# Third stage's forward transform as two products of 64 columns each in place of one of 128

**Profile.** One profiled execution on the slowest core, in us unless ns is written; L12 is line 12 of the kernel. 1 busy time (PEld: TensorE's weight loads), 2 busy tenths in 40 slices (PEclk: granted clock), 3 DMA queues, 4 the chain that ended last, 5 costly groups with the idle time before them and its releaser, 6 DMA issues.

```text
span 766.1 us, 17721 instructions; the slowest of 8 cores (759.8 to 766.1 us)
## 1 busy us (share of the span) xinstructions
PE 706.7 (92%) x7013; PEld 631.5 (82%) x7013; DVE 544.9 (71%) x1338; ACT 439.3 (57%) x906; POOL 148.4 (19%) x150
## 2 busy tenths in 40 slices
PE   4889989999999999988888997999999999999993
PEld 4889989999999999976774567997698779877951
DVE  3878868888888888895986686358736873787362
ACT  3976766676767671507303286268727862885352
POOL 2405032141414141475314310000000000000000
PEclk9999999999999999997999898999999999999998
DMA  8997628191919110008802146027923890485067
GB/s 254 332 313 217 205 66 247 54 280 55 279 56 281 46 52 2 2 1 237 197 0 83 42 115 232 36 88 217 297 62 111 226 312 14 138 261 139 2 150 181
DMA packets 44530, 112.65 MB, mean 147 GB/s; under 512 B 5664, under 2 KB 15520, under 8 KB 44320
## 3 DMA queue, kind: packets, MB, share of 16 engines
q1 hardware_dynamic: 43568, 109.93, 48.7%
q10 hardware_dynamic: 880, 1.59, 0.7%
HBM read 82.98 MB, written 25.17 MB: 141 GB/s over the span
## 4 chain that ended last, share of the span: by engine, by line
PE 43%; DVE 6%; ACT 2%; issue 1%; DMA 1%; POOL 0%; DVEq 0%
PE ps L1255 14%; PE ps L692 8%; PE ps L1283 6%; PE ps L1270 6%; PE ps L948 2%; DVE high_low L725 1%; PE ps L900 1%; PE ps L950 1%; PE ps L906 1%; PE ps L954 1%; PE ps L952 1%; DMA xin<-x_patch 1%; DVE junk L1017 1%; DVE region L1017 1%; PE ps L902 1%
## 5 line engine op out<-in xcount | busy, mean ns | idle before, releaser
L404 PE MATMUL ps<-fwd_scale,xring 128*128 128x128 f32 x1344 | 155.1, 278 | 2.8 <-DVE high_low L538 2.8
L404 PEld LDWEIGHTS ps<-fwd_scale,xring 128*128 128x128 f32 x1344 | 153.0, 194 | 3.2 <-issue 3.2
L320 ACT ACTIVATE high_low<-ps 128x504 f16<-128x504 f32 x192 | 109.1, 591 | 80.0 <-PE ps L472 44.7
L538 DVE SCALAR_TENSOR_TENSOR high_low<-high_low,ps 128x504 f16<-128x504 f16 x192 | 127.9, 669 | 0.0
L375 POOL TENSOR_SCALAR region<-high_low 128x504 f16<-128x504 f16 x64 | 92.2, 1468 | 132.1 <-ACT high_low L320 132.1
L725 DVE SCALAR_TENSOR_TENSOR high_low<-ps,small,high_low 128x504 f16<-128x504 f32 (+1 forms) x128 | 94.5, 741 | 29.7 <-ACT high_low L721 20.1
L1255 PEld LDWEIGHTS ps<-region,high_low 128*128 128x128 f16 x1280 | 105.2, 98 | 7.4 <-issue 4.9
L464 PE MATMUL ps<-high_low 128*128 128x192 f16 x512 | 107.5, 248 | 3.9 <-DVE high_low L538 2.9
L1255 PE MATMUL ps<-region,high_low 128*128 128x192 f16 x1280 | 106.8, 246 | 2.3 <-DVE high_low L725 2.3
L466 PE MATMUL ps<-high_low 128*128 128x192 f16 x512 | 107.4, 248 | 0.0
L692 PE MATMUL ps<-fwd_sb,xin 128*128 128x128 f32 x768 | 103.1, 284 | 4.1 <-DMA xin<-x_patch 3.5
(11 more groups left out here) (224 smaller groups left out, 1038.2 us busy)
## 6 DMA issues: line engine op xcount, KB each, us to landing
xring<-x_gram SPq DMA_DIRECT2D x96, 512.0 KB, 6.0
xin<-x_patch SPq DMA_DIRECT2D x32, 768.0 KB, 6.6
out<-staged SPq DMA_DIRECT2D x192, 128.0 KB, 2.8
high_low<-filter_rows SPq DMA_DIRECT2D x1, 3840.0 KB, 26.1
region<-WBp SPq DMA_DIRECT2D x12, 192.0 KB, 3.4
high_low<-filter_rows SPq DMA_DIRECT2D x2, 960.0 KB, 23.7
wts<-weights ACTq DMA_DIRECT2D x1, 1024.0 KB, 10.3
region<-WBp SPq DMA_DIRECT2D x4, 240.0 KB, 4.1
```

What stands on the lines that cost most here:

```text
L320: act.activation(high[:, 1:, first:first + CHB], psD[b % 4].rearrange("p (q a s) -> p s (q a)", a=2, s=SLOTS)[:, 1:, :], ACT.Copy, scale=1 ...
L404: mm = pe.matmul(psD[b % 4][:, P * q:P * (q + 1)], xring[:, i % XRING, 4 * (b % 2) + q, :], fwd_scale[:, t % 2, :] if t else fwd_chunk[:, ...
L538: dve.scalar_tensor_tensor(out=low[:, 1:, cols], in0=high[:, 1:, cols], scalar=-1.0 if b < B_BANKS else -2.0, in1=v[:, 1:, :], op0=ALU.mul ...
```

**Starting point.**

| | before |
|---|---|
| time, median of 2 (lowest to highest) | 784.09 us (767.78 to 800.39) |
| profiled execution: time, span of its slowest core | 767.87 us, 766.1 us |
| TensorE busy, granted clock of that core | 92% of the span, 0.973 |
| VectorE, ScalarE busy | 71%, 57% |
| TensorE busy from 590 to 700 us | 109.12 of 110 us, clock 1.00 |
| VectorE, ScalarE busy from 590 to 700 us | 79.61 us, 77.50 us |
| forward pieces of stage three (L692): matmul records, busy | 768, 103.1 us |

**Reference program.**

```python
def _conv_ref(x, w_proj, fft_filter):          # P = 8, DIM = 192
    y = jnp.einsum('oc,bchw->bohw', w_proj, x)
    yp = y.reshape(b, c, H // P, P, W // P, P).transpose(0, 1, 2, 4, 3, 5)
    f = jnp.fft.rfft2(yp.astype(jnp.float32))
    f = f * fft_filter
    yp = jnp.fft.irfft2(f, s=(P, P))
    return yp.transpose(0, 1, 2, 4, 3, 5).reshape(b, c, H, W)

# x: (4, 192, 256, 256) float32
x = x + _conv_ref(_gn(x), L0_conv_w_proj, L0_conv_fft_filter)
x = x + _conv_ref(_gn(x), L1_conv_w_proj, L1_conv_fft_filter)
```

**Modification.** Each of the four products of a piece becomes two. Each takes 64 of the 128 weight columns and writes 64 of the 128 PSUM partitions; both stream the same 128 columns of `fwd_sb`. Data, order of the pieces, semaphores and all other engines stay as they are.

```diff
--- before.py
+++ after.py
@@ -689,8 +689,10 @@
             if n >= 4:
                 pe.wait_ge(fwd_low, n - 3)
             for q in range(4):
-                mm = pe.matmul(psF[n % 4][:, q * P:(q + 1) * P], xin[:, part % XIN, q, CA * h:CA * h + CA], fwd_sb[:],
-                               start=True, stop=True)
+                for i in range(2):
+                    first = CA * h + CB * i
+                    mm = pe.matmul(psF[n % 4][CB * i:CB * (i + 1), q * P:(q + 1) * P], xin[:, part % XIN, q, first:first + CB],
+                                   fwd_sb[:], start=True, stop=True)
             mm.then_inc(fwd_ready, 1)
 
         centA = sb("centA", [P, TILE])
```

**Forecast.** TensorE was taken as the bound in the last half. Three stages of about 11.5 cycles at 0.46 us more gave 16 us, the first stage 1 us: from 767.9 to 785 us, range 770 to 822.

**Effect.** New time over old: 1.0229, so slower.

The changed kernel's time is 2.3% above that of the kernel before: the ratio is 1.0229, with a 95% interval of 1.0192 to 1.0266. Its median is 789.45 us of 11 runs (lowest 782.17), that of the kernel before now 769.04 us of 10 (lowest 766.0). The medians also hold executions in which one die ran at a lower clock, which the ratio leaves out. The profiled executions are 784.31 and 767.87 us, 16.4 us apart, with spans of 782.5 and 766.1 us.

What follows compares the result with a forecast made beforehand.

Steps and rivals of the forecast that it cites:

- Where TensorE bounds the kernel: Last half of the kernel: TensorE busy 109.12 of 110 us, turns, pieces and inverses in program order, cycle 3.88 us.
- The sum: Interleaved stages: 3 x 11.5 cycles x 0.46 us = 16 us, plus 1 us for the first stage, on 767.9 us.
- Two halves stream side by side: In a split piece, two column halves stream together, so its streaming stays near 0.86 us despite twice the matmul records.
- The price of a change of tile size: At piece seams: split piece 1.02 us, every turn 0.64, cycle 4.34 us, 0.46 more, from drains and late loads.
- the open point: At split-piece seams: if only a change of rows drains TensorE, time stays at 769 us; no separate chance given.
- The first tile: First-stage pieces stand in a row, with ScalarE and VectorE slow; they add little, say 1 us.
- slower by over 2%: Whole kernel's time: chance 0.54 for slower, against 0.43 for within 2% and 0.03 for faster.
- The rows: Timeline readings of the kernel before, around pieces, turns and inverse, from which the prediction took its step times.

**Why the prediction was right, and what the time consists of.**

**The main cause.** The changed kernel is 2.3% slower (ratio 1.0229) because TensorE changes its tile size between 128x128 and 128x64 at every seam of a turn and a forward piece. Each such change ends the overlap at the seam: the matmuls ahead run out, and the first weight load behind waits instead of hiding. Two runs show it as a pair. With all pieces split but turns and pieces in groups of two, the kernel came back to 1.0028 of the time before (0.9995 to 1.0061), and a cycle of two turns, two pieces and an inverse to 4.01 us. The same regrouping with whole pieces gave 1.0005 (0.997 to 1.004) and 3.90 us. The split's twice as many records were in the first of these, so they aren't the cost. By what it adds to a cycle, one more change of tile size cost 0.11 to 0.17 us: three more in the changed kernel 0.47, one in the regrouped one 0.11.

**Where TensorE bounds the kernel.** The prediction said that the turns, pieces and inverses of the later tiles follow one another on TensorE without a gap. That held but for one short wait: the cycle of two turns, two pieces and an inverse grew from 3.88 to 4.35 us, with the granted clock at 1.00 from 505 to 700 us in both. From the first to the last mixing product the kernel before took 247.7 us on its slowest core and the changed one 263.0, so 15.3 of the 16.4 us between the profiled executions arise there, in the three stages of interleaved work. The sum had 16 us for it, from about 11.5 cycles a stage. The program has ten, 14 us for three stages; most of the rest comes from split pieces ahead of the first of these cycles. In the kernel before, one turn of each stage also waits 0.36 us for VectorE's copy of an earlier turn (1.25 us behind its piece in place of 0.89), which the sum left out, and in the changed kernel that wait is gone.

**Two halves stream side by side.** The prediction took this from four 128x64 records of 192 columns that took 0.48 us. It held: two records start together in a split piece, and two split pieces in a row take 1.90 us, drain included, against 1.88 for two whole ones. It depends on the order of the program. With the four products of one half ahead of the four of the other, the piece took 1.51 us for 1.02, and the kernel 817.86 us. I had expected 1.9 us and about 850 for that order if the halves follow one another, and 1.02 and 784 if they are free of each other: they overlap there in part.

**The price of a change of tile size.** The prediction read it around the inverse, the one step that already had another tile size, and put the split piece at 1.02 us, every turn at 0.64 and the cycle at 4.34. Measured were 1.02 to 1.03, 0.64 and 4.35. The Trainium skill, "TensorEngine Tiling (Array Packing)", Key Properties, says that a change of the tiling mode, not merely of the tile, drains TensorE. The trace agrees, with 0.17 us of idle loader ahead of each group of loads behind a split piece. Here the columns alone change and the rows stay at 128. Whether that drains TensorE too was the open point on which the time might have stayed at 769 us, and it did not.

**Dose.** The price depends on the neighbours as foretold. Thirty pieces split between two turns add two changes of size each and 0.34 us to a cycle, for a ratio of 1.0123 (1.0022 to 1.0225). Thirty pieces split ahead of an inverse, where the size changes anyway, add one and 0.14 us, for 1.0051 (1.0022 to 1.008). The intervals of these two ratios overlap, the first being wide; the traces are what sets them apart, with cycles of 4.22 and 4.02 us and, from the first to the last mixing product, 9.0 us more than before on seven of eight cores against 4.0 on five (5.4 to 5.7 on three).

**The first tile.** The prediction put 1 us on the first tile's pieces, which stand in a row, as a guess. The traces of the eight cores show nothing of it. Mixing began between 472.5 and 479.0 us before, with a median of 476.3, and between 474.1 and 480.2 after, with a median of 476.4. The slowest core alone began 1.2 us later, at 480.2 in place of 479.0, well within that spread, and its trace has a wait of 4.29 us for the patch data there (3.46 before). So what brings the difference of the profiled executions from 15.3 to 16.4 us is chance, and it is luck that it fills the place of a term that was not there: 785 us were forecast and 784.31 profiled.

**Why the forecast leaned only slightly to slower by over 2%.** The sum, 17 us of 767.9, is 2.2%, next to the bound, and so is the measured ratio with its interval of 1.0192 to 1.0266. The kernel is slower beyond doubt, but whether by more than 2% is not settled: the 15.3 us of the three stages alone are 2.0%. The rows fixed the size well; they could not decide on which side of the bound it would fall.

**What to carry to other kernels.**

Price a split into smaller TensorE tiles by its seams, not by its records: here two split pieces in a row, with twice the matmuls, took 1.90 us against 1.88 for two whole ones, but each added change of tile size cost 0.11 to 0.17 us. If a smaller tile is wanted, put its steps next to each other, as two turns and then two pieces, which brought 4.35 us a cycle down to 4.01. And alternate the halves in the program, for with the halves in separate blocks they overlapped only in part (817.86 us, against 784.31 for the alternating order).

**What the runs showed of the hardware.**

- Two column halves of 128x64 run as two streams from the first record on, 0.01 us apart, though the second half's first record stands behind both records of the first half's product in the program. With all eight records of one half ahead, the other half set in after 0.49 us, just behind the fifth of them and ahead of the last three.
- The Trainium skill, "TensorE: Matmul & The Clock Gate", Part 3 (Packing small matmuls), has matmuls start strictly in program order. The run differs: with the products of one half all ahead of the other half's, the sixteen records took 1.51 us (1.02 with the halves alternating). Eight records of one half alone span 0.82 us from first start to last, and the next group follows 0.20 us behind, so eight and then eight in strict order would need about 0.82 + 0.82 + 0.20 = 1.84 us, by this estimate. The measurement decides.
- The busy time of a group can hide its cost. The piece's group grew by 1.0 us and the turn's by 3.8 (60.7 to 64.5), while TensorE's total grew by 17.0 (706.7 to 723.7), since groups that used to overlap at their ends now stand side by side.
